# Two experts regrouped by token tile, and the closing norm done in halves, in an attention and mixture-of-experts layer

## The chip, the cores and the metric

The kernel runs on all 8 cores of one Trainium2 chip. Each core does one of the 8 batch entries (1024 tokens of 256 features) with the whole of the weights; the cores exchange nothing. The metric is the device time in microseconds of the slowest core.

## The reference

Two residual blocks, each normalized before and after:

```python
x = x + layernorm(attention(layernorm(x), W1, b1, W2, b2))   # causal, 16 heads of 16
x = x + layernorm(ffn(layernorm(x), ...))

# ffn: one shared expert and 16 routed ones, all of them computed for every token
scores = sigmoid(x @ gate_w.T)
combine = top 8 of (scores + expert_bias), their scores normalized, times 2.826
y  = sum over e of combine[:, e] * ((silu(x @ w_gate[e].T) * (x @ w_up[e].T)) @ w_down[e].T)
y += (silu(x @ shared_gate.T) * (x @ shared_up.T)) @ shared_down.T
```

x is (8, 1024, 256) in float32; an expert has 256 hidden units.

## The kernel before

**Tiles.** The 1024 tokens of a core are two tiles (t = 0 and 1, NT = 2) of 512 tokens, each of four blocks (SUB = 4) of 128. There are NW = 17 experts, number 0 the shared one. A step n of the expert stage is a pair (expert w, tile t), 34 steps in all; ORDER lists them and `experts_schedule` writes out, by hand, the list of actions that every engine walks through in program order, each doing its own part of each action.

**A step.** `products` (TensorE, PE): gate and up projections, 24 matmuls of 512 columns, every product split in a high and a low part (`three_products`, L274). `hidden`: ScalarE (ACT) takes a tanh (L1016) of each half k, VectorE (DVE) multiplies up silu and the up branch (`gate`, L787 and L789), ScalarE rounds to the high part (L1020), VectorE makes the low part `hl` (L793). `down` (PE): 24 matmuls of 256 columns into the tile's own pair of banks, `ps_y(t)`. VectorE then adds the four blocks, weighted by the router, to `y` (`accumulate`, L809). In the list, `hidden(n+1)` stands ahead of `down(n)`, so VectorE does the gate of step n+1 before the sums of step n.

What `down` waits for is in L1222 to L1224:

```python
pe.wait_ge(s_hl, KC * (n + 1))
if uses(n):                      # earlier steps of the same tile
    pe.wait_ge(s_acc, SUB * (uses(n)[-1] + 1))
```

**Order of steps.** Experts 0 to 3 for tile 0, then for tile 1; from expert 4 on, each expert for tile 0 and then tile 1. So the last four steps, n = 30 to 33, are (15,0), (15,1), (16,0), (16,1). GpSimd (POOL) splits the weights of expert w + 4 when expert w has been used for the last time (`split`, L649, L653); SP loads them into two staging buffers.

**The end.** When expert 16 of a tile is added up, VectorE takes statistics per block (L295) and joins them (L301); GpSimd makes the scale and shift of the tile in four small operations (`root`: L306, L307, the power L309, L312); ScalarE normalizes the four blocks into `xn` (`apply`, L317); VectorE adds them to `x` (L909); SP stores half a tile at a time (L584). The actions `finish 0` and `finish 1` (ScalarE's and VectorE's share of that) are the last two of the list. `xn` serves both tiles, so ScalarE's `finish 1` waits for VectorE's adds of `finish 0`.

Tile names in the trace are those of memory that is used again: `k_stack` holds the experts' weights and the hidden units, `probs` the tanh, the gate and `y`, `normed` is `xn`, `banks` the accumulators.

Of the kernel before, what the change touches and what calls it, by code (L numbers as in the profile page):

```python
# [7 lines left out]
ALU = mybir.AluOpType  # L8
# [9 lines left out]
P = 128  # L18
EPS = 1e-5
S, D, H, DH = 1024, 256, 16, 16  # L20
TILE = 512
NT = S // TILE
SUB = TILE // P
# [13 lines left out]
NW = NE + 1  # L37
# [8 lines left out]
WBUF = 4  # L46
# [31 lines left out]
def with_bank(s):  # L78

    blocks = TILE // D  # L80
    return (s // blocks + 1) * blocks
# [25 lines left out]
class Step:  # L107
# [11 lines left out]
    def __init__(self, kind, *args, bank=None, free=()):  # L119
        self.kind, self.args = kind, args  # L120
        self.bank = bank
        self.free = free
# [107 lines left out]
def experts_schedule():  # L230

    order = [(w, t) for t in range(NT) for w in range(WBUF)] + [(w, t) for w in range(WBUF, NW) for t in range(NT)]
    project = [("project", 1, s) for s in range(SUB)]

    def hidden(n):
        return [*(("products", n, k) for k in range(KC)), ("hidden", n)]

    last = NH - 1  # L240
    steps = [("inverse", last), *hidden(0), ("products", 1, 0), ("norm", last), ("products", 1, 1), ("hidden", 1),
             ("down", 0), *project, ("moments", 1), ("znorm", 1), ("residual", 1), *hidden(2), ("down", 1), *hidden(3),
             ("transpose", 1), ("round", 1), ("down", 2), ("route", 1), ("tanh", 1), ("down", 3), ("by_token", 1),
             *hidden(4), ("choose", 1)]
    for n in range(4, len(order)):
        if n + 1 < len(order):
            steps += hidden(n + 1)
        steps.append(("down", n))
    steps += [("finish", t) for t in range(NT)]
    follow = []  # L250
    for step in steps:
        follow.append(step)
        while follow[-1][0] in NEXT:
            follow.append((NEXT[follow[-1][0]][0], *step[1:]))
    return order, [Step(*step, bank=RING - 1) for step in follow]


ATTENTION, LAST_USES = attention_schedule()
ORDER, EXPERTS = experts_schedule()


# [16 lines left out]
class Norm:  # L278


    def __init__(self, sb, sem, name, exponent):
        self.st = sb(f"{name}_stats", [P, NT, SUB, 6])
        self.mv = sb(f"{name}_meanvar", [P, NT, SUB, 2])
        self.rs = sb(f"{name}_rstd", [P, NT, SUB])
        self.ng = sb(f"{name}_neg_mean", [P, NT, SUB])
        self.sh = sb(f"{name}_shift", [P, NT, SUB])
        self.exponent = exponent
        self.stats, self.aggr, self.power, self.shift, self.done = (
            sem(f"{name}_{k}") for k in ("stats", "aggr", "power", "shift", "done"))

# [5 lines left out]
        self.join(dve, t)  # L296

    def join(self, dve, t):
        dve.wait_ge(self.stats, SUB * (t + 1))
        for s in range(SUB):  # L300
            last = dve.bn_aggr(self.mv[:, t, s], self.st[:, t, s])  # L301
        last.then_inc(self.aggr, 1)

    def root(self, pool, t):
        pool.wait_ge(self.aggr, t + 1)
        pool.tensor_scalar(self.sh[:, t], self.mv[:, t, :, 1], EPS, None, ALU.add).then_inc(self.power, 1)  # L306
        pool.tensor_scalar(self.ng[:, t], self.mv[:, t, :, 0], -1.0, None, ALU.mult).then_inc(self.power, 1)  # L307
        pool.wait_ge(self.power, 3 * t + 2)
        pool.tensor_tensor(self.rs[:, t], self.sh[:, t], self.exponent[:].broadcast_to((P, SUB)), ALU.pow  # L309
                           ).then_inc(self.power, 1)  # L310
        pool.wait_ge(self.power, 3 * t + 3)
        pool.tensor_tensor(self.sh[:, t], self.ng[:, t], self.rs[:, t], ALU.mult).then_inc(self.shift, 1)  # L312

    def apply(self, act, t, src, dst):
        act.wait_ge(self.shift, t + 1)
        for s in range(SUB):
            act.activation(dst(s), src(s), ACT.Identity, bias=self.sh[:, t, s:s + 1], scale=self.rs[:, t, s:s + 1]  # L317
                           ).then_inc(self.done, 1)

# [8 lines left out]
def build(nc, x_in, w1_in, b1c_in, b1v_in, w2_in, gate_in, ebias_in, w_in, ident_in, masks_in,  # L328
# [4 lines left out]
    with ExitStack() as es:  # L333
        def sb(name, shape, dt=F32):
            return es.enter_context(nc.sbuf_tensor(name, shape, dt))

        def sem(name):
            return es.enter_context(nc.semaphore(name))
# [47 lines left out]
        y = pt[:, 1].rearrange("p (t a) n -> p t (a n)", t=NT).rearrange("p t (s d) -> p t s d", s=SUB)  # L386
# [15 lines left out]
        exponent = sb("minus_half", [P, 1])  # L402
# [26 lines left out]
        def ps_y(t):  # L429
            return ps[:, 4 + 2 * t:6 + 2 * t].rearrange("p a (b d) -> p (a b) d", d=D)  # L430

        def heads(step, par, c0, c1):
# [4 lines left out]
        s_bv = sem("b1_of_v_loaded")  # L437
        s_id, s_w1, s_b1, s_mask, s_eb = (sem(n) for n in (
            "ident_loaded", "w1_loaded", "b1_loaded", "masks_loaded", "expert_bias_loaded"))
        norms = [Norm(sb, sem, n, exponent) for n in ("norm_x", "norm_z", "norm_x1", "norm_y")]  # L440
        n_x, n_z, n_x1, n_y = norms
        s_w1h, s_w1l, s_xT, s_xh, s_xl = (sem(n) for n in ("w1_hi", "w1_lo", "transposed", "xT_hi", "xT_lo"))
        s_q, s_qh, s_ql, s_v, s_vc = (sem(n) for n in ("qk_product", "qk_hi", "qk_lo", "v_product", "v_copied"))
# [19 lines left out]
        s_yp, s_acc, s_ob, s_out = sem("y_products"), sem("accumulated"), sem("out_done"), sem("out_stored")  # L463


        def uses(n):

            return [m for m in range(n) if ORDER[m][1] == ORDER[n][1]]

        last_use = {w: max(n for n, (w_, _) in enumerate(ORDER) if w_ == w) for w in range(NW)}  # L470
        LOADS = 3 * 2 * (NT + 1) * 16
        FILLS = 6
# [21 lines left out]
        with nc.Block() as block:  # L494
# [185 lines left out]
            def _(dve):  # L680
# [101 lines left out]
                def gate(n):  # L782
# [8 lines left out]
                    for k in range(KC):  # L791
                        dve.wait_ge(s_hh, KC * n + k + 1)
                        dve.tensor_tensor(hl[:, r, k], h[:, r, k], hh[:, r, k].bitcast(F32), ALU.subtract  # L793
                                          ).then_inc(s_hl, 1)

                def accumulate(n):


                    w, t = ORDER[n]
                    if w:  # L800
                        dve.wait_ge(s_acc, SUB * (uses(n)[-1] + 1))
                    if w == 1:
                        dve.wait_ge(s_route, ROUTE_STEPS * (t + 1))
                    for s in range(SUB):
                        dve.wait_ge(s_yp, SUB * n + with_bank(s))
                        if w == 0:
                            dve.tensor_copy(y[:, t, s], ps_y(t)[:, s]).then_inc(s_acc, 1)
                        else:
                            dve.scalar_tensor_tensor(y[:, t, s], ps_y(t)[:, s], combine[:, t, s, w - 1:w], y[:, t, s],  # L809
                                                     ALU.mult, ALU.add).then_inc(s_acc, 1)  # L810
                    if w == NW - 1:
                        n_y.moments(dve, t, lambda s: y[:, t, s], lambda s: dve.wait_ge(s_acc, SUB * n + s + 1))

                def route(t, tanh):

# [40 lines left out]
                for step in ATTENTION:  # L856
                    token_step(step)
                    if step.kind == "first":
                        n, pr, i, part, par = step.args
# [14 lines left out]
                    if step.kind == "negate":  # L874
                        n, = step.args
# [19 lines left out]
                for step in EXPERTS:  # L895
# [9 lines left out]
                    if step.kind == "finish":  # L905
                        t, = step.args
# [392 lines left out]
```

## Time and profile before

| | us |
|---|---|
| median of 3 runs | 536.94 (536.41 to 539.37) |
| the profiled execution: time | 536.24 |
| its span, slowest core (core 0) | 534.4 |
| spans of the eight cores | 530.6 to 534.4 |
| expert stage, one step | 8.46 |
| last `down` ends | 523.67 |
| end of the last matmul to end of span | 10.7 |

Times in the trace count from the first instruction of the core. The span is that of the slowest core; the device time lies 1.84 us above it. Matmuls overlap, so a matmul's duration is longer than the distance between two starts.

### The profile page before, as it was taken

The page shows a single profiled execution, that of the slowest core. Times are in us where ns is not written, and L with a number is a line of the kernel's source. Part 1 is how long each engine was busy: PE and PEld are TensorE (multiplying, and loading weights), DVE is VectorE, ACT ScalarE, POOL GpSimd, SP SyncE. Part 2 cuts the span into 40 slices and gives each one's busy share as a digit, 9 for nine tenths or more (in the row PEclk, how much of TensorE's full clock was granted, in tenths as well). Part 3 has the DMA queues.
Part 4 walks back from the last instruction along what each step waited for, and adds up shares of the span by engine and source line. Part 5 has one row for each costly group of instructions (what it writes and reads, how often), then busy time and mean ns, then how long its engine had stood idle before and what let it go on. Part 6 is the DMA issues. An engine that isn't in the chain of part 4 may idle for free.

```text
span 534.4 us, 7866 instructions; the slowest of 8 cores (530.6 to 534.4 us)
## 1 busy us (share of the span) xinstructions
PE 500.0 (94%) x2960; PEld 393.4 (74%) x2960; DVE 354.6 (66%) x715; ACT 201.3 (38%) x366; POOL 192.1 (36%) x231
## 2 busy tenths in 40 slices
PE   6799878999899899999999999999999999999991
PEld 3479565676657554688788888888888888888881
DVE  2569883469984984175759666665766667566666
ACT  3441236564363668532322323232232323323233
POOL 2699112232322253112207955324552255400002
PEclk9999798999999999999999999999999999999997
DMA  7149792002000011200000230111101110000002
GB/s 182 45 100 256 130 169 64 3 4 62 3 3 3 1 63 33 88 2 0 2 1 15 105 118 2 60 59 60 53 8 60 59 60 1 0 2 0 1 1 79
DMA packets 14733, 26.15 MB, mean 49 GB/s; under 512 B 6204, under 2 KB 8904, under 8 KB 14696
## 3 DMA queue, kind: packets, MB, share of 16 engines
q1 hardware_dynamic: 13272, 25.43, 17.8%
q0 software_dynamic: 1280, 0.21, 0.5%
q8 instruction: 24, 0.39, 0.3%
q14 instruction: 13, 0.11, 0.1%
q10 hardware_dynamic: 144, 0.00, 0.0%
HBM read 21.14 MB, written 4.19 MB: 47 GB/s over the span
## 4 chain that ended last, share of the span: by engine, by line
PE 76%; POOL 9%; DVE 7%; DMA 3%; ACT 2%; issue 2%; ACTq 0%; SPq 0%; POOLq 0%
PE banks L274 54%; PE banks L1095 13%; PE banks L1192 6%; POOL k_stack L605 4%; DMA q_stack<-neg_max 2%; POOL q_stack L605 2%; PE banks L1097 2%; DVE max L863 1%; POOL q_stack L634 1%; DMA x<-in_x 1%; ACT probs L994 1%; ACT normed L317 1%; DVE probs L809 1%; DVE norm_x_stats L754 1%; DVE norm_y_stats L295 0%
## 5 line engine op out<-in xcount | busy, mean ns | idle before, releaser
L274 PE MATMUL banks<-xT_hi,k_stack 128*128 128x512 f32 x544 | 176.7, 396 | 1.1 <-issue 0.8
L274 PEld LDWEIGHTS banks<-xT_hi,k_stack 128*128 128x128 f32 x544 | 102.3, 188 | 24.9 <-issue 1.7
L863 DVE TENSOR_REDUCE max<-banks 128x1 f32<-128x512 f32 (+3 forms) x160 | 94.0, 627 | 35.6 <-PE banks L1097 24.3
L994 ACT ACTIVATE probs<-banks 128x512 f32<-128x512 f32 (+2 forms) x160 | 82.4, 559 | 82.0 <-PE banks L1097 63.5
L274 PE MATMUL banks<-xT_lo,k_stack 128*128 128x512 f32 x272 | 107.5, 395 | 0.0
L274 PEld LDWEIGHTS banks<-k_stack 128*128 128x128 f32 x816 | 101.9, 190 | 4.3 <-DVE k_stack L793 0.9
L274 PE MATMUL banks<-k_stack 128*128 128x256 f32 x816 | 103.2, 282 | 0.8 <-DVE k_stack L793 0.7
L1016 ACT ACTIVATE probs<-banks 128x512 f32<-128x512 f32 x68 | 40.6, 598 | 162.4 <-PE banks L274 162.3
L787 DVE SCALAR_TENSOR_TENSOR probs<-probs,banks 128x512 f32<-128x512 f32 x68 | 46.7, 686 | 81.7 <-ACT probs L1016 81.6
L649 POOL TENSOR_TENSOR k_stack<-w_stage,one 128x512 fp32r<-128x512 f32 x39 | 45.1, 1155 | 113.7 <-PE banks L274 113.7
L1095 PE MATMUL banks<-q_stack,k_stack 128*128 128x512 f32 (+2 forms) x192 | 69.7, 408 | 7.4 <-DMA q_stack<-neg_max 6.0
L1095 PE MATMUL banks<-k_stack,q_stack 128*128 128x512 f32 (+2 forms) x192 | 68.1, 401 | 1.9 <-DVE k_stack L713 0.9
L1095 PEld LDWEIGHTS banks<-q_stack,k_stack 128*128 128x128 f32 x192 | 36.0, 193 | 32.3 <-DVE max L863 11.4
L274 PEld LDWEIGHTS banks<-xT_lo,k_stack 128*128 128x128 f32 x272 | 51.2, 188 | 10.8
L1020 ACT ACTIVATE k_stack<-probs 128x512 fp32r<-128x512 f32 x68 | 42.7, 628 | 35.7 <-DVE probs L789 35.6
L809 DVE SCALAR_TENSOR_TENSOR probs<-banks,combine,probs 128x256 f32<-128x256 f32 x128 | 53.0, 476 | 2.4 <-PE banks L274 2.4
L653 POOL TENSOR_TENSOR k_stack<-w_stage,k_stack 128x512 fp32r<-128x512 f32 x39 | 50.8, 1303 | 3.0
L793 DVE TENSOR_TENSOR k_stack<-probs,k_stack 128x512 fp32r<-128x512 f32 x68 | 49.0, 722 | 3.0
L789 DVE SCALAR_TENSOR_TENSOR probs<-probs,banks 128x512 f32<-128x512 f32 x68 | 46.7, 687 | 2.4
L1095 PEld LDWEIGHTS banks<-k_stack,q_stack 128*128 128x128 f32 x192 | 36.7, 196 | 15.5 <-DVE max L863 5.4
L1192 PE MATMUL banks<-probs,v 128*32 128x512 f32 (+3 forms) x384 | 41.0, 501 | 2.7 <-ACT probs L994 2.1
L634 POOL DMA_DIRECT2D q_stack<-neg_max x32 | 16.6, 524 | 54.5 <-DVE neg_max L886 54.1
(120 smaller groups left out, 466.3 us busy)
## 6 DMA issues: line engine op xcount, KB each, us to landing
w_stage<-in_w SPq DMA_DIRECT2D x18, 768.0 KB, 4.8
q_stack<-qk_scratch SPq DMA_DIRECT2D x36, 64.0 KB, 2.9
k_stack<-qk_scratch SPq DMA_DIRECT2D x18, 128.0 KB, 4.8
qk_scratch<-qk_hi SPq DMA_DIRECT2D x4, 256.0 KB, 6.4
qk_scratch<-qk_lo SPq DMA_DIRECT2D x4, 256.0 KB, 6.3
out<-x SPq DMA_DIRECT2D x4, 256.0 KB, 2.2
x<-in_x SPq DMA_DIRECT2D x2, 256.0 KB, 4.1
x<-in_x SPq DMA_DIRECT2D x1, 512.0 KB, 9.7
```

Source lines behind the costliest of these rows:

```text
L274: last = pe.matmul(out, a(c), b(c), start=(c == 0 and n == 0), stop=(c == chunks - 1 and n == 2))
L649: pool.tensor_tensor(wh[:, r, a].rearrange("p c n -> p (c n)"), es_[w % STAGES][:, a].rearrange("p c n -> p (c n)"), one[:].broadcast_to(( ...
L653: pool.tensor_tensor(wl[:, r, a], es_[w % STAGES][:, a], wh[:, r, a].bitcast(F32), ALU.subtract).then_inc(s_el, 1)
L787: dve.scalar_tensor_tensor(v[:, k], th[:, k], 1.0, ps_g[:, k], ALU.add, ALU.mult).then_inc(s_g, 1)
L789: dve.scalar_tensor_tensor(h[:, r, k], v[:, k], 0.5, ps_u[:, k], ALU.mult, ALU.mult).then_inc(s_h, 1)
L793: dve.tensor_tensor(hl[:, r, k], h[:, r, k], hh[:, r, k].bitcast(F32), ALU.subtract).then_inc(s_hl, 1)
L809: dve.scalar_tensor_tensor(y[:, t, s], ps_y(t)[:, s], combine[:, t, s, w - 1:w], y[:, t, s], ALU.mult, ALU.add).then_inc(s_acc, 1)
L863: dve.tensor_reduce(m[:, par[0]:par[-1] + 1, pr, i % SUB], heads(step, par, 0, seen(n, i, part)), AX.X, ALU.max).then_inc(s_mx, 1)
L994: act.activation(pt[:, key % PROBS, 2 * pr + par[0]:2 * pr + par[-1] + 1, 0:w], heads(step, par, wide - w, wide), ACT.Exp, scale=float(DH) ...
L1020: act.activation(hh[:, n % 2, k], h[:, n % 2, k], ACT.Copy).then_inc(s_hh, 1)
L1095: last = pe.matmul(o, lhs(par), rhs(par), start=True, stop=mask_at is None)
L1192: last = pe.matmul(po[hd * SLOT:(hd + 1) * SLOT, TILE - w:TILE], vs[:, j, col:col + SLOT], pt[:, key % PROBS, hd, 0:w], start=j == 0, stop ...
```

## The change

The steps of the last two experts are grouped by tile: n = 30 to 33 become (15,0), (16,0), (15,1), (16,1). `finish 0` moves from the end of the list to directly behind `down` of (16,0), which is two steps ahead of the end; it stands ahead of `hidden(33)` and `down(32)`. The closing norm `n_y` works in two pieces of two blocks each: VectorE adds two blocks, takes and joins their moments, then does the other two (`last_moments`); GpSimd's `root` runs once per piece on two columns, and ScalarE's `apply` waits per piece. The other three norms keep one piece. The store of half a tile (L584) and its wait are as they were. The rest of the kernel is unchanged.

```diff
@@ -231,7 +231,8 @@
 
 
 
-    order = [(w, t) for t in range(NT) for w in range(WBUF)] + [(w, t) for w in range(WBUF, NW) for t in range(NT)]
+    order = [(w, t) for t in range(NT) for w in range(WBUF)] + [(w, t) for w in range(WBUF, NW - 2) for t in range(NT)]
+    order += [(w, t) for t in range(NT) for w in (NW - 2, NW - 1)]
     project = [("project", 1, s) for s in range(SUB)]
 
     def hidden(n):
@@ -246,7 +247,9 @@
         if n + 1 < len(order):
             steps += hidden(n + 1)
         steps.append(("down", n))
-    steps += [("finish", t) for t in range(NT)]
+        if order[n] == (NW - 1, 0):
+            steps.append(("finish", 0))
+    steps.append(("finish", 1))
     follow = []
     for step in steps:
         follow.append(step)
@@ -278,13 +281,13 @@
 class Norm:
 
 
-    def __init__(self, sb, sem, name, exponent):
+    def __init__(self, sb, sem, name, exponent, pieces=1):
         self.st = sb(f"{name}_stats", [P, NT, SUB, 6])
         self.mv = sb(f"{name}_meanvar", [P, NT, SUB, 2])
         self.rs = sb(f"{name}_rstd", [P, NT, SUB])
         self.ng = sb(f"{name}_neg_mean", [P, NT, SUB])
         self.sh = sb(f"{name}_shift", [P, NT, SUB])
-        self.exponent = exponent
+        self.exponent, self.pieces = exponent, pieces
         self.stats, self.aggr, self.power, self.shift, self.done = (
             sem(f"{name}_{k}") for k in ("stats", "aggr", "power", "shift", "done"))
 
@@ -296,24 +299,36 @@
         self.join(dve, t)
 
     def join(self, dve, t):
-        dve.wait_ge(self.stats, SUB * (t + 1))
-        for s in range(SUB):
+        for piece in range(self.pieces):
+            self.join_piece(dve, t, piece)
+
+    def join_piece(self, dve, t, piece):
+        each = SUB // self.pieces
+        dve.wait_ge(self.stats, SUB * t + each * (piece + 1))
+        for s in range(each * piece, each * (piece + 1)):
             last = dve.bn_aggr(self.mv[:, t, s], self.st[:, t, s])
         last.then_inc(self.aggr, 1)
 
     def root(self, pool, t):
-        pool.wait_ge(self.aggr, t + 1)
-        pool.tensor_scalar(self.sh[:, t], self.mv[:, t, :, 1], EPS, None, ALU.add).then_inc(self.power, 1)
-        pool.tensor_scalar(self.ng[:, t], self.mv[:, t, :, 0], -1.0, None, ALU.mult).then_inc(self.power, 1)
-        pool.wait_ge(self.power, 3 * t + 2)
-        pool.tensor_tensor(self.rs[:, t], self.sh[:, t], self.exponent[:].broadcast_to((P, SUB)), ALU.pow
-                           ).then_inc(self.power, 1)
-        pool.wait_ge(self.power, 3 * t + 3)
-        pool.tensor_tensor(self.sh[:, t], self.ng[:, t], self.rs[:, t], ALU.mult).then_inc(self.shift, 1)
+        each = SUB // self.pieces
+        for piece in range(self.pieces):
+            count = self.pieces * t + piece
+            subs = slice(each * piece, each * (piece + 1))
+            pool.wait_ge(self.aggr, count + 1)
+            pool.tensor_scalar(self.sh[:, t, subs], self.mv[:, t, subs, 1], EPS, None, ALU.add).then_inc(self.power, 1)
+            pool.tensor_scalar(self.ng[:, t, subs], self.mv[:, t, subs, 0], -1.0, None, ALU.mult).then_inc(self.power, 1)
+            pool.wait_ge(self.power, 3 * count + 2)
+            pool.tensor_tensor(self.rs[:, t, subs], self.sh[:, t, subs], self.exponent[:].broadcast_to((P, each)),
+                               ALU.pow).then_inc(self.power, 1)
+            pool.wait_ge(self.power, 3 * count + 3)
+            pool.tensor_tensor(self.sh[:, t, subs], self.ng[:, t, subs], self.rs[:, t, subs], ALU.mult
+                               ).then_inc(self.shift, 1)
 
     def apply(self, act, t, src, dst):
-        act.wait_ge(self.shift, t + 1)
+        each = SUB // self.pieces
         for s in range(SUB):
+            if s % each == 0:
+                act.wait_ge(self.shift, self.pieces * t + s // each + 1)
             act.activation(dst(s), src(s), ACT.Identity, bias=self.sh[:, t, s:s + 1], scale=self.rs[:, t, s:s + 1]
                            ).then_inc(self.done, 1)
 
@@ -437,7 +452,8 @@
         s_bv = sem("b1_of_v_loaded")
         s_id, s_w1, s_b1, s_mask, s_eb = (sem(n) for n in (
             "ident_loaded", "w1_loaded", "b1_loaded", "masks_loaded", "expert_bias_loaded"))
-        norms = [Norm(sb, sem, n, exponent) for n in ("norm_x", "norm_z", "norm_x1", "norm_y")]
+        norms = [Norm(sb, sem, n, exponent, pieces=2 if n == "norm_y" else 1)
+                 for n in ("norm_x", "norm_z", "norm_x1", "norm_y")]
         n_x, n_z, n_x1, n_y = norms
         s_w1h, s_w1l, s_xT, s_xh, s_xl = (sem(n) for n in ("w1_hi", "w1_lo", "transposed", "xT_hi", "xT_lo"))
         s_q, s_qh, s_ql, s_v, s_vc = (sem(n) for n in ("qk_product", "qk_hi", "qk_lo", "v_product", "v_copied"))
@@ -793,6 +809,13 @@
                         dve.tensor_tensor(hl[:, r, k], h[:, r, k], hh[:, r, k].bitcast(F32), ALU.subtract
                                           ).then_inc(s_hl, 1)
 
+                def last_moments(t, n, half):
+
+                    for s in range(half * SUB // 2, (half + 1) * SUB // 2):
+                        dve.wait_ge(s_acc, SUB * n + s + 1)
+                        dve.bn_stats(n_y.st[:, t, s], y[:, t, s]).then_inc(n_y.stats, 1)
+                    n_y.join_piece(dve, t, half)
+
                 def accumulate(n):
 
 
@@ -802,6 +825,8 @@
                     if w == 1:
                         dve.wait_ge(s_route, ROUTE_STEPS * (t + 1))
                     for s in range(SUB):
+                        if w == NW - 1 and s == SUB // 2:
+                            last_moments(t, n, 0)
                         dve.wait_ge(s_yp, SUB * n + with_bank(s))
                         if w == 0:
                             dve.tensor_copy(y[:, t, s], ps_y(t)[:, s]).then_inc(s_acc, 1)
@@ -809,7 +834,7 @@
                             dve.scalar_tensor_tensor(y[:, t, s], ps_y(t)[:, s], combine[:, t, s, w - 1:w], y[:, t, s],
                                                      ALU.mult, ALU.add).then_inc(s_acc, 1)
                     if w == NW - 1:
-                        n_y.moments(dve, t, lambda s: y[:, t, s], lambda s: dve.wait_ge(s_acc, SUB * n + s + 1))
+                        last_moments(t, n, 1)
 
                 def route(t, tanh):
 
```

## Rows read from the trace of the kernel before

**Rows 1.** The page: busy time by engine, and the chain that ended last

```profile
PE 500.0 (94%) x2960; PEld 393.4 (74%) x2960; DVE 354.6 (66%) x715; ACT 201.3 (38%) x366; POOL 192.1 (36%) x231
...
PE 76%; POOL 9%; DVE 7%; DMA 3%; ACT 2%; issue 2%; ACTq 0%; SPq 0%; POOLq 0%
```

**Rows 2.** Timeline of PE, last two `down`: start, us, instruction, [idle before <-releaser]

```profile
516.85 3.02 PE L274 MATMUL banks<-k_stack 128*128 128x256 f32 x24
520.54 3.13 PE L274 MATMUL banks<-k_stack 128*128 128x256 f32 x24 [0.66 <-DVE k_stack L793]
```

**Rows 3.** Timeline of DVE, last two steps and the end

```profile
511.94 1.65 DVE L809 SCALAR_TENSOR_TENSOR probs<-banks,combine,probs 128x256 f32<-128x256 f32 x4
...
517.68 0.69 DVE L787 SCALAR_TENSOR_TENSOR probs<-probs,banks 128x512 f32<-128x512 f32 x1 [1.39 <-ACT probs L1016]
518.41 0.69 DVE L789 SCALAR_TENSOR_TENSOR probs<-probs,banks 128x512 f32<-128x512 f32 x1
519.01 1.47 DVE L793 TENSOR_TENSOR k_stack<-probs,k_stack 128x512 fp32r<-128x512 f32 x2
...
526.67 0.38 DVE L301 BATCH_NORM_AGGREGATE norm_y_meanvar<-norm_y_stats 128x2 f32<-128x6 f32 x4
...
529.93 1.90 DVE L909 TENSOR_TENSOR x<-x,normed 128x256 f32<-128x256 f32 x4 [1.54 <-ACT normed L317]
```

**Rows 4.** Timeline of DVE in short windows: two sums, two statistics, two aggregations

```profile
520.40 0.87 DVE L809 SCALAR_TENSOR_TENSOR probs<-banks,combine,probs 128x256 f32<-128x256 f32 x2
...
521.97 0.74 DVE L295 BATCH_NORM_STATS2 norm_y_stats<-probs 128x6 f32<-128x256 f32 x2
...
523.40 0.25 DVE L301 BATCH_NORM_AGGREGATE norm_y_meanvar<-norm_y_stats 128x2 f32<-128x6 f32 x2
```

**Rows 5.** Timeline of ACT: a tanh of the last step, the last tile's normalization

```profile
517.05 0.60 ACT L1016 ACTIVATE probs<-banks 128x512 f32<-128x512 f32 x1 [2.20 <-PE banks L274]
...
529.30 2.08 ACT L317 ACTIVATE normed<-probs,norm_y_shift,norm_y_rstd 128x256 f32<-128x256 f32 x4 [1.37 <-POOL norm_y_shift L312]
```

**Rows 6.** Timeline of POOL: last weight split, then root of tile 1

```profile
466.98 1.30 POOL L653 TENSOR_TENSOR k_stack<-w_stage,k_stack 128x512 fp32r<-128x512 f32 x1
...
527.14 0.31 POOL L306 TENSOR_SCALAR norm_y_shift<-norm_y_meanvar 128x4 f32<-128x4 f32 x1 [1.31 <-DVE norm_y_meanvar L301]
...
527.86 1.07 POOL L309 TENSOR_TENSOR norm_y_rstd<-norm_y_shift,minus_half 128x4 f32<-128x4 f32 x1
529.01 0.20 POOL L312 TENSOR_TENSOR norm_y_shift<-norm_y_neg_mean,norm_y_rstd 128x4 f32<-128x4 f32 x1
```

**Rows 7.** Timeline of the store queue: the last issue

```profile
531.86 0.37 SPq L584 DMA_DIRECT2D out<-x  x1
```

**Rows 8.** Timeline of PE: matmuls at both clocks, and two restarts behind idle time

```profile
51.98 1.26 PE L1095 MATMUL banks<-k_stack,q_stack 128*128 128x512 f32 x5
...
58.21 0.76 PE L1095 MATMUL banks<-q_stack,k_stack 128*128 128x512 f32 x1 [2.42 <-DMA q_stack<-neg_max]
...
62.29 1.59 PE L1095 MATMUL banks<-k_stack,q_stack 128*128 128x512 f32 x3
...
81.13 0.64 PE L1095 MATMUL banks<-q_stack,k_stack 128*128 128x512 f32 x1 [3.55 <-DMA q_stack<-neg_max]
```

**Rows 9.** Windows of 0.2 us, core 0: engines' busy time, granted clock, DMA share, GB/s

```profile
57.20:57.40 0.20, 0.00 (x0) 0.00 (x0) 0.20 (x1) 0.00 (x0) 0.00 (x0) 0.95 0.23 82
...
64.20:64.40 0.20, 0.20 (x3) 0.20 (x2) 0.20 (x2) 0.00 (x0) 0.00 (x0) 0.98 0.83 102
...
84.60:84.80 0.20, 0.20 (x3) 0.20 (x2) 0.00 (x0) 0.20 (x1) 0.20 (x1) 0.78 0.06 6
...
528.40:528.60 0.20, 0.00 (x0) 0.00 (x0) 0.00 (x0) 0.00 (x0) 0.20 (x1) 0.55 0.00 0
```

**Rows 10.** Timeline of PE on core 5: its last `down`

```profile
517.15 3.14 PE L274 MATMUL banks<-k_stack 128*128 128x256 f32 x24 [0.66 <-DVE k_stack L793]
```

**Rows 11.** Windows of 0.25 us on core 5: the clock behind its last matmul

```profile
525.29:525.54 0.25, 0.00 (x0) 0.00 (x0) 0.00 (x0) 0.00 (x0) 0.25 (x1) 0.57 1.00 348
```

## Prediction

> **What bounds the kernel now.** I read the page first: TensorE (PE) is busy for 94% of the span and carries 76% of the chain that ended last [rows 1]. The last expert steps are packed: PE goes from the 24 wide matmuls of a step's `products` into the 24 narrow ones of `down` with no idle time marked, until the very end, where the last `down` waits 0.66 us for VectorE's `hl` (L793) [rows 2]. A reorder of steps can therefore win nothing inside the PE stream; what is open to it is the tail behind PE. The second view is the order of instructions on VectorE, ScalarE and GpSimd in that tail [rows 3 to 6], and on the store queue [rows 7]. The last `down` ends at 520.54 + 3.13 = 523.67 us, the span at 534.4 us, so the tail is 10.73 us. In it VectorE, still busy with tile 0's moments, adds the last product and does tile 1's moments until 527.05 [rows 3]; GpSimd's root takes 527.14 to 529.21 [rows 6]; ScalarE's four normalizations take 2.08 us [rows 5]; the last residual add ends at 531.83 [rows 3], and the last store is issued at 531.86 and holds the span to 534.4 [rows 7]. The third view is PE's granted clock behind idle stretches [rows 8 to 11], since the change can make one.
>
> **Nothing changes up to the last four steps.** Expert 16's weights are wanted one step sooner (step 31 for 32, 8.4 us). GpSimd's last split ends at 468.3 us [rows 6], some 26 us ahead of step 31's products; if that cover were gone, PE would wait. The new step 31, (16,0), needs step 30's sums (same banks), which are a whole `products` ahead, as in the first four steps of the stage. I cost both at nothing. Step 32, now (15,1), has the `products`, `down` and times that (16,0) has in the rows.
>
> **What is added ahead of the last gate.** Behind step 31 VectorE now has the sums and moments of tile 0 in halves, then, in its own order, the four residual adds of `finish 0`, and only then the gate of step 33; ScalarE has the four normalizations of `finish 0` ahead of the tanh of step 33. Both run in program order, so whatever `finish 0` waits for, the last gate waits for.
>
> Step 31's sums start at 511.94 us [rows 3], whichever expert they are of. Half of the work is two sums 0.87, two statistics 0.74, two aggregations 0.25 [rows 4], 1.79 us with the overlaps that the rows show, so the halves are ready at 513.73 and 515.52. GpSimd's root starts 0.09 us behind. Over four columns it takes 2.07 us, 1.07 of it the power (L309) [rows 6]. No row shows it on two columns. Upper bound: unchanged, 2.07. Lower bound: the power shrinks to what the product beside it costs, 0.20, which gives 1.20. Half of the power's excess over 0.20 would give 1.64; I take halfway between that and unchanged, 1.85, as the only width that a row shows is nearest to it. So the first half is there at 513.82 + 1.85 = 515.67; the second starts behind it at 515.74 and ends at 517.59. ScalarE normalizes the last two blocks from 517.68 on: 0.49 between starts, 0.60 each [rows 5], so the last starts at 518.17, and the tanh of step 33 runs from 518.66 to 519.26. VectorE has done the last add of tile 0 about then, and the gate starts at 519.29.
>
> In the run before, the same gate had its first half behind it when its second half began at 517.68, and `hl` was ready 2.80 us later, at 520.48 [rows 3]. Now both halves are queued: two more operations at 0.73 us between starts, 1.46. `hl` is ready at 519.29 + 1.46 + 2.80 = 523.55 us, 3.1 us late.
>
> **A new wait behind it.** `down` waits until the last sums into the same banks are done (L1224). Step 33's predecessor in tile 1 was two steps back; now it is step 32, directly before it. VectorE does those sums behind the gate: 523.47 + 1.65 = 525.12 us [rows 3]. So the last `down` starts at about 525.18 instead of 520.54, 4.64 us late. The same steps with the root at 1.20 (second piece from 515.61, its moments being ready at 515.52) put the gate at 518.51 and the `down` at 524.40 (3.86 late); with the root at 2.07 it is 525.62 (5.08 late). If `finish 0` cost no time at all, the wait for the sums would still put the start behind 520.40 + 1.65, at 522.1, 1.56 late.
>
> **The clock.** PE is then idle from 519.87 to 525.18 us, 5.3 us (4.5 to 5.75 by the bounds). In the rows the granted clock fell from 2.4 to 1.2 GHz inside an idle stretch of 2.42 us, at 57.4 [rows 8, 9]; at the end of the kernel it fell 4.75 us behind the last matmul on core 0 [rows 2, 9], and on core 5, the slowest of the eight to fall, 5.0 us behind it [rows 10, 11]. So I take it as fallen when the last `down` starts. Matmuls at 1.2 GHz were 0.48 us from start to start where they were 0.22 at 2.4 [rows 8], and the clock came back 3.5 us behind one restart and 6.0 us behind the other [rows 8, 9]. At twice the time the whole `down` takes 6.3 us; with the clock back 3.5 us in, 13 of 24 matmuls are slow and it takes 4.9. I take 5.6, 2.5 us over the 3.13 of now. Bounds: nothing (clock kept) and 3.1.
>
> The Trainium skill, page "TensorE: Matmul & The Clock Gate", section "Seeing it yourself", lists one run in which the clock fell 5.2 us behind the last matmul. Taken as the rule, the shorter half of my idle bounds would find the clock still high, and the sum would lose its 2.5 us; this trace has it earlier in each row shown, at 5.0 us and less [rows 8 to 11], so the rows decide against it here.
>
> **What the tail gains.** Tile 0's normalization, adds and stores are gone from it; its adds and moments no longer stand ahead of tile 1's. Behind the last matmul only half a tile is left: VectorE's 3.38 us become 1.82 (minus 1.56); ScalarE's 2.08 become 0.49 + 0.60 for two normalizations [rows 5] (minus 0.99); the root 2.07 becomes 1.85 (minus 0.22, bounds 0 and 0.87). The first half's root is over by then if the `down` is slow. The last store is the same 256 KB piece at the same price [rows 7]; tile 0's stores go out with nothing beside them on SP. Together minus 2.77.
>
> **Sum:** 4.64 + 2.5 - 2.77 = 4.4 us on a span of 534.4, so 538.8. The profiled execution took 536.24 us, which gives 540.6; it lies 0.7 us under the shown median of 536.94. I forecast 540.8 us.
>
> **Rivals.** (1) The clock stays up, because the idle stretch is at its short end. For it: on core 5 it held for 5.0 us [rows 10, 11]. Against it: my stretch is longer than that, and the other falls in the rows came sooner. Then 4.64 - 2.77 plus some 0.4 in which the second half's root queues behind the first's, 2.3 us: 538.5 to 539.2; with the short root as well 0.6, 536.8.
>
> (2) The stall does not form and the change is not slower: `finish 0` is through before 517.68 us, when the last gate's second half wants VectorE. From that point it decides. Then only the wait for step 32's sums is left, 1.56, with the clock kept: 1.56 - 2.77 = minus 1.2 us, 535.0 to 535.7. Against it: even the lower bound of the root puts the gate at 518.51, 0.8 us too late. The time saved in the tail speaks for it; the order on the two engines against it.
>
> (3) The stall is longer: the root on two columns costs all of 2.07 us in both places, and the clock stays low for the whole `down`, at the ratio of 2.2 of the rows (0.48 to 0.22) and not 2. 5.08 + 3.7 - 2.55 = 6.2 us: 542.4 to 543.1.
>
> **How the numbers follow.** The likeliest case, late gate and low clock, 0.72, spans 539.2 to 542.2. Clock kept 0.13; no stall 0.06; longer stall 0.09. What the kernel's measurement can tell from no change is about 0.5%, 2.7 us. The range leaves out the no-stall case, the low end of the kept clock and the end of the longest stall: 537.9 to 542.6. Slower by over 0.5% comes from the likeliest case but for its lowest end and from the longer stall, 0.78; within 0.5% from the kept clock, that low end and nearly all of the no-stall case, 0.19; faster by over 0.5% would need more than the whole tail gain without any of the stall, 0.03.
>
> **What would show it.** In the trace of the changed kernel: the two root pieces for tile 0 end near 515.7 and 517.6 us (as the run before counts time); ScalarE's tanh of the last step starts behind the normalizations near 518.7; PE's last `down` is preceded by 5.3 us of idle that VectorE's sums (L809's successor), not `hl`, end; the granted clock falls to 0.5 ahead of it or in it, and the `down` takes 4.9 to 6.3 us; from its end to the end of the span 8.0 us in place of 10.73. I would be wrong if the last gate starts as early as before, if the clock stays at 1.00, or if the root on two columns is much shorter or longer than 1.85 us.

## The result, and the profile after

| | before | after |
|---|---|---|
| median of 20 runs each | 538.26 us | 541.0 us |
| profiled execution, slowest core | 534.4 us (core 0) | 541.4 us (core 1) |
| start of step 31's `down` on that core | 508.39 us | 511.40 us |
| from there to the end of the span | 26.0 us | 30.0 us |
| the same on all eight cores | 26.0 to 26.2 | 29.0 to 30.0, median 29.7 |

Ratio 1.0056 with a 95% interval of 1.0040 to 1.0072, so 2.1 to 3.9 us slower; 540.8 was forecast. In a few runs of either kernel the cores of one die ran at a lower granted clock and took far longer; the medians count them, the ratio leaves them out.

The spans of the two profiled executions differ by 7.0 us, but 3.0 of it was there when step 31's `down` began. The change has no part in that as far as the trace shows: the steps up to there follow each other at 8.46 us in both kernels, with no idle time of PE in the last of them, and cores of one execution lie as far apart. So I read the **last stretch**, from the first matmul of step 31's `down` to the end of the span. It varies by under 0.2 us over the eight cores of the kernel before and isolates the change: 3.7 us at the median.

PE in the changed kernel, the last three `down` (start, us, instruction, [idle before <-releaser]):

```profile
511.40 3.03 PE L277 MATMUL banks<-k_stack 128*128 128x256 f32 x24
...
519.86 3.02 PE L277 MATMUL banks<-k_stack 128*128 128x256 f32 x24
527.91 5.35 PE L277 MATMUL banks<-k_stack 128*128 128x256 f32 x24 [5.03 <-DVE probs L834]
```

Against [rows 2]: the idle time ahead of the last `down` is 5.03 us in place of 0.66, what ends it is no longer `hl` but the sums (L834), and the same 24 matmuls take 5.35 us in place of 3.13. What held VectorE up stands in its own timeline:

```profile
514.95 0.87 DVE L834 SCALAR_TENSOR_TENSOR probs<-banks,combine,probs 128x256 f32<-128x256 f32 x2
515.74 0.74 DVE L816 BATCH_NORM_STATS2 norm_y_stats<-probs 128x6 f32<-128x256 f32 x2
516.52 0.25 DVE L309 BATCH_NORM_AGGREGATE norm_y_meanvar<-norm_y_stats 128x2 f32<-128x6 f32 x2
...
519.16 0.92 DVE L934 TENSOR_TENSOR x<-x,normed 128x256 f32<-128x256 f32 x2 [0.69 <-ACT normed L332]
521.10 0.92 DVE L934 TENSOR_TENSOR x<-x,normed 128x256 f32<-128x256 f32 x2 [1.03 <-ACT normed L332]
522.08 0.69 DVE L803 SCALAR_TENSOR_TENSOR probs<-probs,banks 128x512 f32<-128x512 f32 x1
...
526.12 1.65 DVE L834 SCALAR_TENSOR_TENSOR probs<-banks,combine,probs 128x256 f32<-128x256 f32 x4
...
533.30 0.88 DVE L834 SCALAR_TENSOR_TENSOR probs<-banks,combine,probs 128x256 f32<-128x256 f32 x2 [0.56 <-PE banks L277]
...
534.87 0.25 DVE L309 BATCH_NORM_AGGREGATE norm_y_meanvar<-norm_y_stats 128x2 f32<-128x6 f32 x2
...
537.88 0.92 DVE L934 TENSOR_TENSOR x<-x,normed 128x256 f32<-128x256 f32 x2 [1.81 <-ACT normed L332]
```

The last gate (L803) starts at 522.08, directly behind tile 0's adds (L934), though PE had ended its products some 2 us before; then come `hl` and, at 526.12, the sums of step 32, for which the last `down` waits. GpSimd's roots and ScalarE's part of `finish 0`, two views:

```profile
517.50 0.71 POOL L321 TENSOR_TENSOR norm_y_rstd<-norm_y_shift,minus_half 128x2 f32<-128x2 f32 x1
...
519.19 0.97 POOL L321 TENSOR_TENSOR norm_y_rstd<-norm_y_shift,minus_half 128x2 f32<-128x2 f32 x1
520.24 0.20 POOL L324 TENSOR_TENSOR norm_y_shift<-norm_y_neg_mean,norm_y_rstd 128x2 f32<-128x2 f32 x1
```

```profile
520.47 1.10 ACT L332 ACTIVATE normed<-probs,norm_y_shift,norm_y_rstd 128x256 f32<-128x256 f32 x2 [0.85 <-POOL norm_y_shift L324]
521.47 1.06 ACT L1041 ACTIVATE probs<-banks 128x512 f32<-128x512 f32 x2
```

ScalarE's two tanh of the last step (L1041) stand directly behind the normalization of tile 0's second half, which waited for the second root. The first tanh ends at 522.05, as late as the last of VectorE's adds (522.02), so either of the two would have held the gate alone. The clock, in windows of the same core (length, busy time of PE, PEld, DVE, ACT, POOL, granted clock, DMA share, GB/s):

```profile
524.50:525.50 1.00, 0.00 (x0) 0.00 (x0) 0.91 (x2) 0.63 (x1) 0.00 (x0) 1.00 0.00 0
525.50:526.50 1.00, 0.00 (x0) 0.00 (x0) 0.99 (x2) 0.00 (x0) 0.00 (x0) 0.83 0.00 0
...
527.91:528.91 1.00, 0.99 (x5) 1.00 (x6) 0.00 (x0) 0.00 (x0) 0.00 (x0) 0.50 0.08 16
...
531.91:533.26 1.35, 1.35 (x7) 1.15 (x6) 0.79 (x4) 0.00 (x0) 0.35 (x2) 0.60 0.00 0
```

It fell to 1.2 GHz at about 526.2, 3.3 us behind the last matmul and 1.7 ahead of the last `down`, and came back shortly before its end. On core 2 it was still at 1.00 when the last `down` started, after the same 5.03 us, and fell inside it: 4.60 us for the 24 matmuls, the shortest of the eight.

### The profile page after: what moved, and what is told of

The parts are those of the page before. It is cut to its first block, busy times and chain, and to the rows that moved or that the text cites. A ratio compares the mean times of both kernels' runs of the same rounds, so it can differ in the third digit from the quotient of the medians.

```text
span 541.4 us, 7874 instructions; the slowest of 8 cores (534.3 to 541.4 us)
## 1 busy us (share of the span) xinstructions
PE 507.1 (94%) x2960; PEld 398.7 (74%) x2960; DVE 355.2 (66%) x715; ACT 201.4 (37%) x366; POOL 194.4 (36%) x239
## 4 chain that ended last, share of the span: by engine, by line
PE 78%; DVE 9%; DMA 3%; POOL 3%; ACT 3%; issue 3%; ACTq 0%; SPq 0%; POOLq 0%
PE banks L277 54%; PE banks L1120 13%; PE banks L1217 6%; DMA q_stack<-neg_max 2%; DVE max L888 2%; PE banks L1122 2%; PE banks L1096 1%; ACT normed L332 1%; POOL q_stack L650 1%; DMA x<-in_x 1%; ACT probs L1019 1%; DVE probs L805 1%; DVE probs L834 1%; DVE probs L803 1%; PE banks L1056 1%
## 5 line engine op out<-in xcount | busy, mean ns | idle before, releaser
L277 PEld LDWEIGHTS banks<-k_stack 128*128 128x128 f32 x816 | 104.2, 194 | 8.6 <-issue 5.8
L277 PE MATMUL banks<-k_stack 128*128 128x256 f32 x816 | 105.4, 286 | 5.1 <-DVE probs L834 5.0
L1041 ACT ACTIVATE probs<-banks 128x512 f32<-128x512 f32 x68 | 40.4, 598 | 157.2 <-PE banks L277 157.1
L803 DVE SCALAR_TENSOR_TENSOR probs<-probs,banks 128x512 f32<-128x512 f32 x68 | 46.7, 687 | 79.3 <-ACT probs L1041 79.2
L834 DVE SCALAR_TENSOR_TENSOR probs<-banks,combine,probs 128x256 f32<-128x256 f32 x128 | 53.2, 476 | 6.1 <-PE banks L277 6.1
```

Source lines behind the costliest of these rows:

```text
L277: last = pe.matmul(out, a(c), b(c), start=(c == 0 and n == 0), stop=(c == chunks - 1 and n == 2))
L803: dve.scalar_tensor_tensor(v[:, k], th[:, k], 1.0, ps_g[:, k], ALU.add, ALU.mult).then_inc(s_g, 1)
```

## The experiments

Ten kernels, in three groups that were each compared with the kernel before on one chip. **Theory A** is the prediction's: `finish 0` makes the last gate late, PE waits for it and for the sums, and the clock falls because that stretch is long. **Theory B:** the halves cost the time, with twice as many small operations. **Theory C:** the wait for the sums into the same banks is the main cost, wherever `finish 0` stands. All kernels are read by the same four numbers, the last stretch and its parts (medians of eight cores, some with their extremes). The first is the time from the end of the `down` before to the start of the last one; PE is idle in it, but for the two kernels whose extra matmuls fill most of it:

| kernel | gap ahead of last `down` | last `down` | behind it | last stretch | ratio to before (95%) |
|---|---|---|---|---|---|
| before | 0.67 | 3.14 | 10.7 | 26.0 | 1 |
| the change | 5.03 | 5.2 (4.6 to 5.4) | 8.1 | 29.7 (29.0 to 30.0) | 1.0056 (1.0040 to 1.0072) |
| order alone | 2.33 | 4.6 (3.1 to 4.6) | 10.0 | 28.4 (27.0 to 28.6) | 1.0065 (1.0044 to 1.0086) |
| order alone, PE kept busy | 2.32 | 3.1 | 10.0 | 26.9 | 1.0018 (1.0003 to 1.0033) |
| order alone, other banks | 0.67 | 3.1 | 10.0 | 25.3 | 0.9975 (0.9959 to 0.9991) |
| halves alone | 0.67 | 3.1 | 10.1 | 25.4 | 1.0006 (0.9984 to 1.0028) |
| `finish 0` at the end | 2.33 | 4.6 (3.1 to 4.6) | 8.5 (8.3 to 8.7) | 26.8 (25.6 to 26.9) | 1.0035 (1.0019 to 1.0051) |
| `finish 0` between | 2.33 | 4.6 (3.1 to 4.6) | 8.0 (7.8 to 8.2) | 26.3 (24.9 to 26.6) | 1.0022 (1.0006 to 1.0037) |
| the change, other banks | 3.38 | 4.5 (3.1 to 5.5) | 8.0 | 27.2 (26.0 to 28.4) | 1.0034 (1.0018 to 1.0049) |
| the change, PE kept busy | 5.03 | 3.1 | 8.1 | 27.7 | 1.0033 (1.0016 to 1.0050) |
| `finish 0` on GpSimd, other banks | 1.30 | 3.1 | 8.0 | 24.0 | 0.9977 (0.9958 to 0.9997) |
| no `finish 0` ahead, other banks | 0.67 | 3.1 | 8.4 (8.3 to 8.5) | 23.7 | 0.9960 (0.9946 to 0.9974) |

The whole time is that of the slowest of eight cores and carries all that happens ahead of step 31. In eight of the eleven changed kernels the change of the stretch lies inside the ratio's interval; it lies at its lower edge for the order alone and `finish 0` between (0.44% and 0.06% by the stretch); `finish 0` at the end is slower by its ratio than its stretch explains (0.15% against 0.19% at the least). What the rest is stays open.

**`finish 0` at the end.**

```diff
-        if order[n] == (NW - 1, 0):
-            steps.append(("finish", 0))
-    steps.append(("finish", 1))
+    steps += [("finish", t) for t in range(NT)]
```

> The changed kernel with one thing put back: finish 0 is again directly ahead of finish 1, at the end of the list. The order by tile and the halves stay. I read the last stretch, from the first matmul of the down of step 31 to the end of the span: 26.0 us before, 29.0 to 30.0 (median 29.7) in the changed kernel. Theory A (finish 0 holds up the last gate, and the low clock follows from that idle time): the last gate is on time again, PE idles only about 2.2 us, for the sums of step 32, the clock stays at 1.00, last stretch 25.4 us (25.0 to 25.9), the whole 0.1% under the kernel before. Theory B (the halves cost the time, by twice as many small operations): no great change, 29 us or more. Theory C (the wait for the sums into the same banks is the main cost): that wait is still there, so 28 us or more.

The stretch fell from 29.7 to 26.8 and the idle time from 5.03 to 2.33: the place of `finish 0` is what made the last gate late. But my 25.4 came out, at 25.6, on one core alone, and theory C's 28 on none. Here are the last two `down` of core 6 and then of core 7 of this kernel:

```profile
518.49 3.02 PE L275 MATMUL banks<-k_stack 128*128 128x256 f32 x24
523.84 4.61 PE L275 MATMUL banks<-k_stack 128*128 128x256 f32 x24 [2.33 <-DVE probs L832]
```

```profile
513.17 3.02 PE L275 MATMUL banks<-k_stack 128*128 128x256 f32 x24
518.52 3.11 PE L275 MATMUL banks<-k_stack 128*128 128x256 f32 x24 [2.32 <-DVE probs L832]
```

and the granted clock in the first 2 us of each of these last `down`:

```profile
523.84:525.84 2.00, 2.00 (x13) 2.00 (x14) 0.00 (x0) 0.00 (x0) 0.00 (x0) 0.77 0.04 8
```

```profile
518.52:520.52 2.00, 2.00 (x17) 2.00 (x18) 0.22 (x1) 0.00 (x0) 0.00 (x0) 1.00 0.00 0
```

The same 2.33 us of idle time brought the clock down on core 6, about 1.1 us into the `down` (a mean of 0.77 between 1.00 and 0.50), and not on core 7. Seven of the eight cores were like core 6. Theory A had the clock stay up; that step of it fell.

**`finish 0` between the last two `down`.** The same lines, with (NW - 2, 1) for (NW - 1, 0).

> The changed kernel with finish 0 moved to between the last two down steps, behind the last gate and behind the sums of step 32. Theory A: the four adds of tile 0 fit into VectorE's wait for the last down, which starts about 2.2 us behind the one before it; the clock stays up; last stretch 25.0 us (24.6 to 25.6), 0.2% under the kernel before. Theory B: 29 us or more. Theory C: 28 us or more, the wait for the sums being kept.

26.3, and 24.9 on the one core whose clock stayed up. The adds of tile 0 do fit into VectorE's wait; the clock takes the gain back. Theory C's 28 missed here too. Theory B is out by this run and the one above: halves and twice as many roots are in both.

**The change, other banks.**

```diff
-                    if uses(n):
+                    if n == len(ORDER) - 1:
+                        pe.wait_ge(s_acc, SUB * (n - 1))
+                    elif uses(n):
...
-                        three_products(pe, ps_y(t)[:, s], lambda c: hh[:, b, c, tok], lambda c: hl[:, b, c, tok],
+                        three_products(pe, ps_y(banks_of(n))[:, s], lambda c: hh[:, b, c, tok], lambda c: hl[:, b, c, tok],
```

`banks_of(n)` is 0 for the last step and the step's own tile else; the sums are read with the same choice.

> The changed kernel, but the last down writes to tile 0's banks, which are long free, and waits for the sums of step 31 only. finish 0 stays where the change put it. Theory A: the last down starts when hl is ready, 1.7 us sooner than in the changed kernel, PE idles 3.4 us in place of 5.0, and the clock falls on some cores and late: last stretch 27.3 us (26.3 to 28.4). Theory C: this removes the main cost, 26 us or less. Theory B: 29.7 us as before the edit.

27.2, as A had it: idle 3.38, clock low on six cores. The wait for the sums, with what it adds to the low clock, costs 2.4 us in the changed kernel, and it is not the whole.

**The change, PE kept busy.**

```diff
+                    if n == len(ORDER) - 1:
+                        pe.wait_ge(s_acc, SUB * (n - 1))
+                        for i in range(IDLE):
+                            pe.matmul(ps[:, 4], wh[:, r, 0, 0, 0:P], xh[:, t, 0], start=True, stop=True)
                     pe.wait_ge(s_hl, KC * (n + 1))
```

IDLE is 20.

> The changed kernel with 20 extra matmuls of 512 columns between the last two down steps, ahead of the last one's waits, into tile 0's banks, which nothing reads any more; about 4.3 us of work inside the 5.0 us of idle time. All waits of the last down stay. Theory A: the granted clock stays at 1.00, the last down takes 3.1 us in place of 4.6 to 5.4, last stretch 27.7 us (27.3 to 28.1), 2.0 less than the changed kernel. If the low clock costs nothing (the last down is slow for another cause): 29.7 us.

The extra work and the last `down`:

```profile
520.37 4.83 PE L1251 MATMUL banks<-xT_hi,k_stack 128*128 128x512 f32 x20
525.56 3.11 PE L278 MATMUL banks<-k_stack 128*128 128x256 f32 x24 [0.36 <-DVE probs L835]
```

The last `down` starts no sooner (5.03 us behind the one before it, as in the changed kernel) and takes 3.11 us on all cores; 27.7. The low clock is worth 2.0 us of the change.

**Halves alone.** The order list and the place of `finish 0` as before, the norm in halves.

> One part of the change alone: the closing norm in halves. The order of the experts and the place of finish 0 are those of the kernel before. Theory A: the halves by themselves give a little: VectorE is still the bound with tile 0's moments ahead of tile 1's, only the last two blocks' normalization is shorter; last stretch 25.7 us (25.3 to 26.1) against 26.0, the whole within 0.1% of the kernel before. Theory B (the halves cost the time): 28 us or more.

25.4 on every core, 0.6 less than before: the halves do not cost the time, and by the stretch they give a little, which the whole time (1.0006) cannot tell from nothing. The gain is not the shorter normalization that was expected: ScalarE's last normalization waits for VectorE's adds of tile 0, since both use `xn`, so it is in one piece again:

```profile
529.98 2.08 ACT L329 ACTIVATE normed<-probs,norm_y_shift,norm_y_rstd 128x256 f32<-128x256 f32 x4 [1.91 <-DVE x L931]
```

It starts 4.99 us behind the last matmul in place of 5.63: the first two blocks' root is over by then, and the second root, which ends at 530.46, is hidden behind their normalization.

**Order alone.** The order list of the change, pieces=1, `finish 0` at the end.

> The other part alone: the experts by tile, the closing norm over a whole tile at once, and finish 0 directly ahead of finish 1 at the end. Theory A: PE idles about 2.2 us for the sums of step 32, at full clock, and the last tile's norm is no shorter than before; last stretch 26.5 us (26.1 to 26.9), the whole 0.1% over the kernel before. Theory C (the wait for the sums is the main cost of the change): 28 us or more.

The last two `down`:

```profile
518.75 3.02 PE L275 MATMUL banks<-k_stack 128*128 128x256 f32 x24
524.10 4.59 PE L275 MATMUL banks<-k_stack 128*128 128x256 f32 x24 [2.32 <-DVE probs L823]
```

28.4, and 27.0 on the core whose clock stayed up. This went as theory C had it, not A: of the 3.7 us of the whole change, the order by itself makes 2.4. A's idle time was right; A's clock wasn't. The two runs that follow take the 2.4 apart.

**Order alone, PE kept busy** (8 extra matmuls in place of 20).

> The order alone, with its wait kept, and 8 extra matmuls of 512 columns (1.7 us) in the 2.33 us of idle time, into tile 0's banks. If the low clock behind a short idle stretch is what makes the last down 4.6 us long: 3.1 us on all eight cores and a last stretch of 27.0 us (26.8 to 27.2), the value that the order alone had on the one core where the clock stayed up. If the length comes from elsewhere: 28.4.

The extra work and the last `down`:

```profile
520.06 2.03 PE L1240 MATMUL banks<-xT_hi,k_stack 128*128 128x512 f32 x8
522.54 3.10 PE L276 MATMUL banks<-k_stack 128*128 128x256 f32 x24 [0.46 <-DVE probs L824]
```

26.9 on all eight cores: 1.5 us of the 2.4 were the clock.

**Order alone, other banks.**

> The order alone (experts by tile, closing norm over a whole tile, finish 0 at the end), but the last down writes to tile 0's banks and waits for the sums of step 31 only. The order alone had 2.33 us of idle time ahead of the last down and a last stretch of 28.4 us. If the wait for the sums into the same banks makes both the idle time and the low clock: idle 0.67 us as before the change, clock at 1.00, last down 3.1 us, last stretch 25.2 us (24.8 to 25.6), below the 26.0 of before, since tile 0's moments no longer stand ahead. If the order costs time by something else: 27 us or more.

The last two `down`:

```profile
519.61 3.02 PE L275 MATMUL banks<-k_stack 128*128 128x256 f32 x24
523.29 3.14 PE L275 MATMUL banks<-k_stack 128*128 128x256 f32 x24 [0.66 <-DVE k_stack L811]
```

25.3, idle 0.67. The order as such gives 0.7 us; the wait for the sums into the same two banks, with the clock that it brings down, costs 3.1.

**`finish 0` on GpSimd, other banks.** GpSimd normalizes and adds tile 0 directly behind its root, and the last `down` has tile 0's banks; of the edit, GpSimd's part:

```diff
+                    if step.kind == "finish" and step.args[0] == 0:
+                        n_y.apply_beside(pool, 0, lambda s: y[:, 0, s], lambda s: xn[:, s])
+                        for s in range(SUB):
+                            pool.wait_ge(n_y.done, s + 1)
+                            pool.tensor_tensor(x[:, 0, s], x[:, 0, s], xn[:, s], ALU.add).then_inc(s_ob, 1)
```

> The changed kernel with both waits taken away: finish 0 (normalization and adds of tile 0) is done by GpSimd alone, which has nothing else to do then, and the last down writes to tile 0's banks. Same arithmetic. Theory A: the last gate is on time, PE idles under 1 us, and the tail keeps its gain: last stretch 23.2 us (22.7 to 24.0), 2.8 us or 0.5% under the kernel before. Theory B: no better than the changed kernel less its idle time, 26 us or more. If GpSimd's work beside VectorE slows the last gate, PE's idle time is over 1.5 us and the stretch 24 to 25.

24.0, faster than the kernel before (ratio 0.9977). The idle time is 1.30 and not under 1. The gate is on time, but VectorE's two `hl` and GpSimd's adds ran at the same time (VectorE, then GpSimd):

```profile
520.08 2.10 DVE L818 TENSOR_TENSOR k_stack<-probs,k_stack 128x512 fp32r<-128x512 f32 x2
```

```profile
520.48 3.68 POOL L702 TENSOR_TENSOR x<-x,normed 128x256 f32<-128x256 f32 x4
```

2.10 us for what takes 1.47 in [rows 3], which is the missing 0.63. One by one, the two `hl` took 0.97 and 1.21 us, and the adds beside them 1.16 and 1.17, where the last add took 0.73. The Trainium skill, page "SBUF — State Buffer", section "SBUF: two separate sides", has VectorE's operations with two SBUF inputs and GpSimd's contend for one pair of ports, as an exclusive lock in which the first comer runs on and the other is blocked. The trace agrees on the contention, by these numbers. Who came first does not come out of the `hl`: the first of them began 0.40 us ahead of the add and was longer too, but a normalization of GpSimd (L339, 519.96 to 520.52) was already under way. It comes out of the root's power, here in this kernel (GpSimd, then VectorE) and then in the change:

```profile
528.24 0.72 POOL L321 TENSOR_TENSOR norm_y_rstd<-norm_y_shift,minus_half 128x2 f32<-128x2 f32 x1
528.27 0.44 DVE L943 TENSOR_TENSOR x<-x,normed 128x256 f32<-128x256 f32 x1 [0.72 <-ACT normed L332]
```

```profile
519.19 0.97 POOL L321 TENSOR_TENSOR norm_y_rstd<-norm_y_shift,minus_half 128x2 f32<-128x2 f32 x1
519.16 0.43 DVE L934 TENSOR_TENSOR x<-x,normed 128x256 f32<-128x256 f32 x1 [0.69 <-ACT normed L332]
```

The power took 0.72 us where it began 0.03 ahead of VectorE's add and 0.97 where it began 0.03 behind, each on all eight cores. To that extent the first comer does run on; but the add behind the power was not blocked for the power's whole length, as it took 0.44 us, against 0.42 with GpSimd idle.

**No `finish 0` ahead of the last gate, other banks.** ScalarE normalizes both tiles into `y` itself, tile 0 behind the last gate; VectorE adds tile 0 at the very end; the last `down` has tile 0's banks. Of the edit, the order and ScalarE's part:

```diff
-        if order[n] == (NW - 1, 0):
-            steps.append(("finish", 0))
-    steps.append(("finish", 1))
+        if order[n] == (NW - 2, 1):
+            steps.append(("finish_norm", 0))
+    steps += [("finish_norm", 1)] + [("finish", t) for t in range(NT)]
...
-                        after(act, s_ob, SUB * t)
-                        n_y.apply(act, t, lambda s: y[:, t, s], lambda s: xn[:, s])
+                        n_y.apply(act, t, lambda s: y[:, t, s], lambda s: y[:, t, s])
```

> The changed kernel with both waits taken away in another way than by GpSimd: ScalarE normalizes tile 0 behind the last gate, into y itself (so nothing of tile 1 waits for xn), VectorE adds tile 0 at the very end, while it waits for tile 1's norm, and the last down writes to tile 0's banks. Same arithmetic. Theory A: idle 0.67 us, clock at 1.00, last stretch 23.0 us (22.7 to 23.6), 3.0 us or 0.55% under the kernel before. If tile 0's work cannot be hidden in that wait: 24 us or more.

Its last `down`, and VectorE's adds behind the last moments, in two views:

```profile
521.53 3.14 PE L277 MATMUL banks<-k_stack 128*128 128x256 f32 x24 [0.66 <-DVE k_stack L813]
```

```profile
526.77 2.07 DVE L938 TENSOR_TENSOR x<-x,probs 128x256 f32<-128x256 f32 x6
529.57 0.92 DVE L938 TENSOR_TENSOR x<-x,probs 128x256 f32<-128x256 f32 x2 [0.72 <-ACT probs L332]
```

23.7, the best of all: ratio 0.9960 to the kernel before. Six adds are over when the last two blocks' normalization is ready, so they cost nothing. It misses A's 23.0 by 0.7. VectorE's last moments end 2.19 us behind the last matmul, where the prediction's tail has 1.82, as at full clock VectorE is still at the first two blocks when PE ends; and the last root, beside VectorE's adds, takes 1.95 us, where the undisturbed ones take 1.6.

## Where the prediction was right, and the step that missed

- **The late gate.** Moved to the time axis of the run before (less 3.01 us), the tanh of the last step starts at 518.46 (518.66 was forecast), the gate at 519.07 (519.29), the sums at 523.11 (523.47), the last `down` at 524.90 (525.18). The step was right, and `finish 0` at the end shows its worth: 2.9 us of stretch, of which 2.70 is idle time.
- **What was costed at nothing.** The weights wanted a step sooner and step 30's sums cost nothing: the steps up to step 31's `down` stay 8.46 us apart.
- **The root on two columns.** 1.85 us was taken, and the two that count have it: the second of tile 0 takes 1.87, the last of tile 1 1.87 at the median (1.78 to 2.05). That is luck in part. Undisturbed, the root takes 1.6, with the power at 0.71 against 1.05 on four columns; these two are longer beside VectorE's adds, which the prediction did not reckon with. The bounds held all of them.
- **The new wait for the sums.** Present as described, worth 2.4 us in the change and 3.1 in the order alone.
- **The clock.** Fallen, as forecast, on seven cores ahead of the last `down` and on core 2 inside it; 2.0 us, where 2.5 was taken from bounds of 0 and 3.1.
- **The tail.** 8.06 us at the median where 8.0 was forecast, from 10.73.
- **The sum.** 4.36 (idle) + 2.05 (clock) - 2.7 (tail) = 3.7 us of stretch where the prediction summed 4.4: its first term was 0.3 and its second 0.5 too high. The whole is 2.1 to 3.9 us slower. That 540.8 came within 0.2 us of the median is in part luck: the sum was too high, but it was added to a profiled execution of 536.24 us, and the 20 runs of the kernel before have a median of 538.26.
- **What missed: when the clock falls, and with it the price of the second rival.** The prediction let the clock fall because PE would idle for 4.5 to 5.75 us, and priced the case without a stall, with PE waiting for the sums alone, at minus 1.2 us "with the clock kept". The order alone, `finish 0` at the end and `finish 0` between have that case: 2.33 us of idle time, and the clock falls on seven of eight cores, for 1.5 us. That case is 0.3 us (`finish 0` between) to 0.8 us (at the end) slower than before by the stretch, not faster. [rows 8] had the hint, an idle stretch of 2.42 us with the fall inside it; I weighed the clock's fall behind the last matmul of the kernel more heavily. Why the clock of one core in eight stayed up after the same 2.33 us is open. The Trainium skill, page "TensorE: Matmul & The Clock Gate", section "Seeing it yourself", lists one run in which the clock fell 5.2 us behind the last matmul. The trace after does not agree with that as a rule: on core 1 the fall came 3.3 us behind it.

So the 3.7 us are made of: order 2.4 (wait 1.66, clock 1.46, tail minus 0.74); halves minus 1.6 on top of that order (minus 0.6 on the old one); `finish 0` ahead of the last gate 2.9, with the halves in place. The parts are those of this sequence of steps.

## What to carry to other kernels

Work moved off the tail of one engine goes into the queue of another: look at what stands behind it in program order, and put it behind the last thing that the bound engine waits for, not ahead of it. Grouping steps by their output makes each wait for the one before it; alternate the buffers at least where nothing long stands between them. Price an idle stretch of PE with what the clock does behind it: here 1.66 us more of waiting cost 3.1.

## What the runs showed of the hardware that was not expected

- With the same 2.33 us of idle time the clock fell on seven cores and stayed up on one, in each of three kernels (order alone, `finish 0` at the end, `finish 0` between). Extra matmuls in the idle time kept it up on all eight cores in both kernels that had them.
- GpSimd's power on 128x2 takes 0.71 us, on 128x4 1.05 (median of its calls before); the other three operations of the root take the same on two columns as on four (0.19 to 0.25), save some beside VectorE's adds (up to 0.49).
- Beside each other, VectorE's `hl` and GpSimd's adds both grew longer, by 0.25 to 0.5 us each. The root's power took 0.97 us begun 0.03 us behind one of VectorE's adds and 0.72 begun 0.03 us ahead of one.
